# A new order for all steps of a four-layer kernel, without its 16 steps of filler matmuls

### What does this kernel compute?

```python
x = L0_attn_x                                   # (16, 256, 128)
x = _layernorm(x + _L0_attn_ref(x, ...))        # rmsnorm, 16 heads of 64, windows of 64 tokens + 16 memory keys
x = _layernorm(x + _L0_ffn_ref(x, ...))         # fp4_quant_dequant of x, weights and h; silu(gate) * y; down
x = _layernorm(x + _L1_attn_ref(x, ...))        # 16 heads, 256 x 256 scores + bias, softmax, output projection
x = _layernorm(x + _L1_ffn_ref(x, ...))         # top 8 of 16 experts by sigmoid gates, and one shared expert
return x
```

### Which lines change?

All numbers of the timetable are new, and the kind `warm` is gone from the list of steps, from the timetable and from TensorE's program. No other step is added, removed or altered. The six products that TensorE issues before the first step (`WARMING`) stay.

```diff
-        "warm": each(range(WARMS)),
...
 TIMETABLE = {
-    "rms": (0, 7),
-    "scale": (1, 13),
-    "mem": (11, 34),
-    "turn0": (4, 21),
-    "w0": (2, 3, 5, 6, 8, 17, 18, 22),
-    "qk0": (12, 14, 15, 16, 29, 30, 31, 32, 43, 44, 45, 46, 55, 62, 66, 78),
...
-    "P0": (76, 77, 148, 157),
-    "qx": (92, 93, 94, 95, 96, 97, 98, 99, 163, 164, 165, 166, 167, 172, 175, 176),
-    "xq": (103, 187),
-    "down": (155, 239),
-    "warm": (9, 10, 24, 25, 82, 89, 109, 110, 115, 133, 158, 159, 168, 169, 206, 207),
-    "qk1": (170, 171, 174, 177, 188, 223, 232, 233, 252, 255, 256, 265, 267, 280, 308, 309),
-    "v1": (179, 180, 220, 240, 286, 287, 311, 321),
-    "norm_attn1": (288, 289, 345, 346),
+        "rms": (1, 8),
+        "scale": (2, 14),
+        "mem": (6, 30),
+        "turn0": (3, 28),
+        "w0": (0, 4, 5, 7, 11, 16, 17, 23),
+        "qk0": (9, 10, 12, 13, 25, 26, 27, 32, 36, 45, 48, 51, 61, 81, 83, 86),
...
+        "P0": (67, 72, 144, 146),
+        "qx": (77, 78, 84, 85, 87, 88, 89, 90, 151, 152, 154, 155, 157, 159, 161, 164),
+        "xq": (98, 171),
+        "down": (142, 223),
+        "qk1": (156, 158, 162, 163, 195, 202, 210, 227, 239, 242, 243, 254, 271, 275, 283, 300),
+        "v1": (169, 183, 213, 225, 248, 253, 297, 310),
+        "norm_attn1": (272, 273, 331, 333),
...
-WARMS = 16
...
-                elif kind == "warm":
-                    follow = [x for x in plan[plan.index(step):] if x[0] in ("V0", "V1")][0]
-                    done_of, older_of = (outs0_full, "O0") if follow[0] == "V0" else (outs1_full, "V1")
-                    if (older := done_of.before(follow, 2)):
-                        ready = o0_ready if follow[0] == "V0" else o1_ready
-                        pe.wait_ge(*ready.after((older_of, *older[1:])))
-                    elif follow[0] == "V1":
-                        pe.wait_ge(*o0_ready.after(last_v0))
-                    to = done_of.number[follow] % 2
-                    for _ in range(2):
-                        pe.matmul(outs[:, to, 0:P], ident[:, :], ident[:, :], start=True, stop=True)
```

More of the change, by code:

```diff
@@ L151 @@
 TIMETABLE = {
-    "rms": (0, 7),
-    "scale": (1, 13),
-    "mem": (11, 34),
[16 rows of a table removed]
[L171 to L175, removed]
-    "down": (155, 239),
-    "warm": (9, 10, 24, 25, 82, 89, 109, 110, 115, 133, 158, 159, 168, 169, 206, 207),
-    "norm_ffn0": (156, 242),
-    "line": (57,),
[13 rows of a table removed]
[L193 to L198, removed]
[8 rows of a table removed]
+        "rms": (1, 8),
+        "scale": (2, 14),
+        "mem": (6, 30),
[16 rows of a table added]
+        "gate": (101, 102, 174, 175),
+        "upper": (103, 104, 178, 179),
+        "qh": (105, 107, 116, 118, 120, 122, 124, 128, 132, 137, 106, 113, 117, 119, 121, 123, 126, 138, 139, 141,
+         180, 182, 187, 190, 193, 196, 198, 201, 203, 207, 181, 185, 189, 191, 194, 197, 199, 208, 212, 214),
+        "hT": (135, 136, 217, 222),
+        "down": (142, 223),
+        "norm_ffn0": (145, 228),
+        "line": (91,),
[13 rows of a table added]
+        "gates": (288, 354),
+        "route": (287, 290, 293, 302, 349, 350, 352, 355),
+        "combT": (307, 372),
+        "up": (316, 321, 325, 329, 335, 340, 344, 347, 353, 360, 361, 363, 376, 377, 382, 383, 387, 394, 399, 400,
+         405, 411, 416, 420, 423, 424, 430, 433, 442, 443, 447, 456, 458, 467),
+        "mix": (320, 322, 334, 339, 343, 345, 348, 358, 359, 362, 369, 374, 380, 381, 385, 390, 392, 396, 403, 406,
[8 rows of a table added]
 }
```

### What does the profiler show before the change?

The page is one execution under the profiler, slowest core; times in us unless marked ns, Lnnn a source line. Parts: engine busy times, 40 slices in busy tenths (PEclk is TensorE's granted clock), DMA queues, the critical chain, the costliest instruction groups (busy, mean ns, idle before and its releaser), DMA issues.

```text
span 201.2 us, 5251 instructions; the slowest of 8 cores (199.5 to 201.2 us)
## 1 busy us (share of the span) xinstructions
PE 189.1 (94%) x1840; PEld 159.7 (79%) x1840; DVE 164.2 (82%) x581; ACT 144.2 (72%) x401; POOL 80.7 (40%) x110
## 2 busy tenths in 40 slices
PE   7858999999999989899998999999999999999991
PEld 6747887899679987667685967877675999999990
DVE  1459999898999679989999889898892598769863
ACT  3366776856797505899769899969999477756752
POOL 3069313592252341620001200743313756958740
PEclk9999999999999999999999999999999999999999
DMA  5898000899914942004000000170405900391000
GB/s 109 176 226 184 2 5 3 95 153 270 203 23 110 192 136 105 0 0 119 3 2 0 3 0 0 28 249 3 156 7 123 297 0 0 54 325 48 3 28 26
DMA packets 11258, 17.43 MB, mean 87 GB/s; under 512 B 1632, under 2 KB 8416, under 8 KB 11232
## 3 DMA queue, kind: packets, MB, share of 16 engines
q1 hardware_dynamic: 11232, 17.10, 35.6%
HBM read 16.27 MB, written 0.82 MB: 85 GB/s over the span
## 4 chain that ended last, share of the span: by engine, by line
PE 66%; DVE 13%; ACT 8%; DMA 4%; POOL 4%; issue 2%; SPq 1%; DVEq 0%; ACTq 0%; POOLq 0%
PE shared L742 6%; PE shared L608 5%; ACT e L1011 5%; PE outs L727 4%; PE shared L610 4%; PE shared L609 4%; PE scores L799 4%; DMA ident_x<-in_ident_x 4%; PE turned L709 4%; PE turned L815 3%; PE outs L834 3%; DVE e L1155 3%; PE scores L685 2%; PE shared L767 2%; DVE e L1167 2%; PE turned L897 2%
## 5 line engine op out<-in xcount | busy, mean ns | idle before, releaser
L1011 ACT ACTIVATE e<-e,neg_max 128x256 f32<-128x256 f32 x64 | 31.6, 505 | 0.0
L974 ACT ACTIVATE pT<-turned 128x512 f32<-128x512 f32 (+1 forms) x48 | 25.9, 592 | 3.5 <-PE turned L815 3.2
L1386 POOL TENSOR_TENSOR h_lo<-pT,h_hi 128x256 fp32r<-128x256 f32 x31 | 22.4, 740 | 7.9 <-ACT h_hi L1056 7.7
L1155 DVE CUSTOM_DVE_ANT_0 e<-scores,bias 128x256 f32<-128x256 f32 x64 | 23.3, 419 | 2.4 <-PE scores L799 2.3
L608 PE MATMUL shared<-xT_hi,w_hi 128*128 128x256 f32 x64 | 20.0, 312 | 2.2 <-ACT kT L957 1.7
L1167 DVE TENSOR_SCALAR e<-e,inv_sum 128x256 f32<-128x256 f32 x64 | 19.9, 353 | 1.1
L799 PE MATMUL scores<-kT,qT 64*128 64x256 f32 x128 | 18.1, 401 | 0.9 <-DVE neg_max L1155 0.9
L1361 POOL TENSOR_TENSOR experts_lo<-raw,experts_hi 128x384 fp32r<-128x384 f32 x9 | 8.8, 1010 | 24.4 <-ACT experts_hi L943 24.4
L609 PE MATMUL shared<-xT_lo,w_hi 128*128 128x256 f32 x64 | 18.0, 282 | 0.0
L610 PE MATMUL shared<-xT_hi,w_lo 128*128 128x256 f32 x64 | 18.0, 281 | 0.0
L1356 POOL TENSOR_TENSOR e<-e,inv_sum 128x320 f32<-128x320 f32 x16 | 11.1, 722 | 16.2 <-DVE inv_sum L1144 16.2
(11 more groups left out here) (219 smaller groups left out, 567.8 us busy)
## 6 DMA issues: line engine op xcount, KB each, us to landing
bias<-line_scratch SPq DMA_DIRECT2D x16, 192.0 KB, 6.2
raw<-in_w_qkv SPq DMA_DIRECT2D x10, 256.0 KB, 7.4
v<-comb_scratch SPq DMA_DIRECT2D x4, 512.0 KB, 6.8
qT<-comb_scratch SPq DMA_DIRECT2D x4, 512.0 KB, 10.1
raw<-in_experts SPq DMA_DIRECT2D x3, 576.0 KB, 3.7
raw<-in_experts SPq DMA_DIRECT2D x2, 768.0 KB, 4.3
w_out<-in_w_out SPq DMA_DIRECT2D x2, 512.0 KB, 4.7
raw<-in_w_qkv SPq DMA_DIRECT2D x4, 128.0 KB, 4.8
```

The source lines that it names most:

```text
L974: act.activation(pT[0:rows, b, part], turned[0:rows, part], ACT.Copy).then_inc(ready.sem, 1)
L1011: ins = act.activation(part, part, ACT.Exp, bias=neg_max[:, b, c:c + 1], scale=-1.0, accum_out=prob_sum[:, b, c:c + 1])
L1155: dve.tensor_tensor_reduce(e[:, b, c * SEQ:(c + 1) * SEQ], scores[:, par, qt * SEQ:(qt + 1) * SEQ], bias[:, half * HALF + 2 * pair + par, ...
L1386: pool.tensor_tensor(h_lo[:, g % RING, :], h[:, g % 3 * SEQ:(g % 3 + 1) * SEQ], h_hi[:, g % RING, :].bitcast(F32), ALU.subtract).then_inc( ...
```

### What were the times without the change?

| | before |
|---|---|
| time, median of 3 runs (lowest to highest) | 204.91 us (204.74 to 205.91) |
| span of the profiled execution, slowest core (all cores) | 201.2 us (199.5 to 201.2) |
| PE matmul busy / weight load busy | 189.1 us (94%) / 159.7 us (79%) |
| VectorE (DVE) busy | 164.2 us (82%) |
| ScalarE (ACT) busy | 144.2 us (72%) |
| GpSimd (POOL) busy | 80.7 us (40%) |
| granted TensorE clock, mean of each core | 0.996 to 1.000 |
| share of the chain that ended last: PE, DVE, ACT | 66%, 13%, 8% |
| matmuls of the `warm` steps (line L700) | 8.9 us busy in 64 records |

### What was predicted before the run?

The prediction took TensorE to bound the kernel from about 20 to 70 us, with VectorE nearly full. It summed 204.9 - 2.87 (filler) + 0.5 (waits for VectorE), nothing for order, to 202.5 us, range 199.8 to 207 us.

### Faster or slower?

New time over old: 1.072, so slower.

The kernel became slower: 219.68 us, the median of four executions (219.0 us at the lowest), against 204.91 us, a ratio of 1.072 with a 95% interval from 1.067 to 1.077.

What follows compares the result with a forecast made beforehand.

Steps and rivals of the forecast that it cites:

- The term for the order: Where TensorE is full, order can't shorten it; where the chain passes through VectorE, a microsecond or so either way; counted as nothing.
- The term for the filler: 24 filler records off the last-ending chain, in the TensorE-bound stretch: gains 2.87 us, with 0.5 us back for waits on VectorE.
- The eight records of filler behind the layer norm: At 71.71 us, while the layer norm passes through VectorE and GpSimd, TensorE would wait anyway: removing them gives nothing.
- The way to the other side: Without filler, clock halves behind layer norm, doubling some 5 us; worse order 1.5 us; 208.5 us (slower by over 1%: 0.24).

### Why was the prediction wrong?

**The main cause, which the prediction did not have.** The new order puts long instructions of GpSimd (the splits of weights into a high and a low part, and one scaling of weights) beside certain instructions of VectorE on tensors in SBUF (TENSOR_SCALARs, and operations with two inputs there), and these then last until GpSimd's has ended: 2,136 ns instead of 344 ns for one normalising step that met a GpSimd instruction of 2.10 us. VectorE's 581 instructions took 176.2 us instead of 164.2 us. With 24 such instructions of GpSimd made short (the outputs are then not the reference's) and without filler, the new order took 204.85 us and the old one 205.88 us; with them at full length, 219.68 and 206.50 us. So the whole 13.2 us that the order costs hangs on the length of these 24: on the collisions, whose sum fell from 15.3 to 3.0 us, and what follows from them. The other engines' waits for GpSimd did not shrink (5.2 and 5.4 us). The rest of the 14.8 us that the kernel lost is the missing filler, some 1.5 us.

The Trainium skill, SBUF — State Buffer, section "Who interferes with whom", says that VectorE and GpSimd share one pair of SBUF ports as an exclusive lock, held for the whole instruction, and that VectorE's `tensor_scalar` and copies in a 2-port mode, or any instruction with two SBUF inputs against a GpSimd instruction that reads SBUF, take part in it. The trace agrees: the normalising step, usually 344 ns long, ended 0.08 us after GpSimd's, and a product of two tensors in SBUF took 1,599 ns where the median of its kind is 508, while the instruction with `scores`, in PSUM, as an input kept its 420 ns. That the TENSOR_SCALARs ran in a 2-port mode is not shown by any run here.

**The term for the order.** The prediction said that order can't shorten TensorE's full stretch, can hurt only by opening waits, and wins or loses a microsecond or so elsewhere; it put nothing for it in its sum. This is the step that failed: the order costs 13.2 us. The prediction took durations as fixed and let order change only waits. From 40 to 60 us TensorE's busy time went from 19.87 to 16.99 us, as VectorE, with 18.42 of 20 us before, had little room for anything longer; with the 24 instructions short it was 18.83 us in the same stretch. That VectorE was nearly full was read rightly; what could make its instructions longer was not asked. The evidence was in the profile of before: GpSimd has 80.7 us of work and VectorE 164.2 us, and yet just 1.8 us of stretching was to be found. So few collisions between two engines that busy are a property of the old order, and a new one could lose it.

**The term for the filler, 2.87 us less 0.5 us.** The prediction counted the filler's records on the chain that ended last as a gain. This term has the wrong sign. With the filler removed alone the kernel took 206.50 us, 1.5 us more than before. In the gap behind the layer norm TensorE now had 2 records in 2 us instead of 15, and on six of the 8 cores the clock went from 1.00 to 0.50 for the projections behind it, which then started 0.21 us apart instead of 0.12. The gain of the records and the loss of the clock weren't measured apart: 1.5 us of loss is their sum.

**The eight records of filler behind the layer norm.** The prediction said that removing them gives nothing, as TensorE would wait there anyway. They fill a wait indeed, but the clock fell where they were gone, and the sum gave that no term. The Trainium skill, TensorE: Matmul & The Clock Gate, section "What's actually happening", says that the clock is gated by how busy TensorE has been, with half rate as its idle state. The trace agrees: 0.50 after the thin stretch and 1.00 again after a full one.

**The way to the other side.** The prediction's rival was that the clock falls behind the layer norm, with some 5 us of work at half speed, and that a worse order costs another 1.5 us, together 208.5 us. The place and the mechanism of its first half were right, and its price was near: with the gain of 2.87 us taken off, 5 us come to some 2 us, and 1.5 us was measured; it is the half that carried less. Its second half names the order, which is the cause, but as waits for 1.5 us and not as longer instructions for 13.2 us. Some of the clock's loss in after is itself a consequence: TensorE was busy for 1.60 of 4 us beside the collisions at 140 us, and the clock fell near 144 us on six cores; with short splits it did not. How much of the 13.2 us is that, was not isolated. One core of after had a mean clock of 1.000 and still took 210.7 us, where the cores of the new order with short splits took 198.6 to 203.2 us; so the larger part needs no clock.

**The range**, 199.8 to 207 us, left no room for an order that lengthens work; 219.68 us lies far outside.

### What carries over to other kernels?

When only the order of instructions changes, don't take durations as constants: ask for each long GpSimd instruction what VectorE does beside it, and whether that is of a kind that was stretched here (a TENSOR_SCALAR from SBUF to SBUF, or two inputs in SBUF). Compare the busy time of an engine that executes the same instructions; where it grew (here by 12.0 us), look at minimum, median and maximum of its groups before looking at waits. Filler products may cost time where TensorE is full (not isolated here), and may pay for themselves in a wait that would let its clock fall; take them out one place at a time.

### What did the runs show of the hardware that was not expected?

A short instruction of VectorE can be stretched to several times its length: the scaling of `e` took 341 ns at the least and 1,202 ns at the most in after, and 345 to 356 ns over all 64 with short splits. The loss is about as large as the stretching: 13.5 us more stretching (15.3 - 1.8) and 13.2 us more time, of which a part is the clock's. VectorE's share of the chain that ended last is no sign of it: 39% with the collisions, and still 32% with short splits. GpSimd was lengthened as well: its own scaling of `e` in layer 0 took 820 ns on the mean instead of 722, and 82.9 us in all instead of 80.7.

The clock's fall differs from core to core within one execution of one program. In after one core showed 1.000 and its neighbours 0.966 to 0.983, and their spans ranged from 210.7 to 216.6 us; in the profiled execution of before, with no fall until the last microseconds, they ranged from 199.5 to 201.2 us. With short splits six cores fell for some 2 to 6 us between 6 and 16 us, where only two of after did.
